# Four graph layers on one core: rows of layers 1 to 3 split in SBUF and turned by transposing DMAs in place of TensorE

**Profile.** The page is one execution under the profiler, slowest core; times in us unless marked ns, Lnnn a source line. Parts: engine busy times, 40 slices in busy tenths (PEclk is TensorE's granted clock), DMA queues, the critical chain, the costliest instruction groups (busy, mean ns, idle before and its releaser), DMA issues.

```text
span 2282.4 us, 42015 instructions
## 1 busy us (share of the span) xinstructions
PE 2201.4 (96%) x16753; PEld 1226.9 (54%) x16753; DVE 1661.9 (73%) x2827; ACT 1018.7 (45%) x1649; POOL 952.6 (42%) x1438
## 2 busy tenths in 40 slices
PE   7899999999999999999999999999999999999967
PEld 4455555555555555555555555555555555555534
DVE  4686777877677776777877687776777867677775
ACT  3544444444354534444444354534444444354433
POOL 4253444435354353444435354353434435354341
PEclk9899999999999999999999999999999999999988
DMA  5200000000000100000000000100001000000000
GB/s 171 93 1 19 20 11 29 1 29 11 19 20 1 38 2 19 20 10 29 2 28 11 20 20 1 38 1 19 20 6 33 1 24 15 19 20 1 19 1 19
DMA packets 26370, 49.13 MB, mean 22 GB/s; under 512 B 3520, under 2 KB 3520, under 8 KB 26176
## 3 DMA queue, kind: packets, MB, share of 16 engines
q1 hardware_dynamic: 26176, 46.45, 6.2%
HBM read 29.66 MB, written 16.78 MB: 20 GB/s over the span
## 4 chain that ended last, share of the span: by engine, by line
PE 80%; DVE 11%; ACT 4%; issue 2%; POOL 1%; DMA 0%; DVEq 0%; ACTq 0%; POOLq 0%; SPq 0%
PE bank_p L272 48%; PE bank_b L272 15%; DVE pt_lo L1091 4%; PE bank_s L440 4%; PE bank_b L330 2%; PE bank_w L448 2%; PE bank_b L374 2%; ACT pt_hi L730 2%; PE bank_w L461 2%; PE bank_b L356 1%; DVE bn L957 1%; PE bank_w L464 1%; DVE work L1112 1%; DVE x_late L1116 1%; PE bank_w L413 1%
## 5 line engine op out<-in xcount | busy, mean ns | idle before, releaser
L1349 POOL TENSOR_SCALAR var_eps<-mean_var 128x1 f32<-128x1 f32 x320 | 78.1, 244 | 805.9 <-DVE mean_var L960 802.7
L1367 POOL TENSOR_TENSOR work<-work,row_max 128x512 f32<-128x512 f32 x128 | 133.5, 1043 | 192.8 <-DVE row_max L1078 191.6
L1091 DVE SCALAR_TENSOR_TENSOR pt_lo<-bank_w,pt_hi 64x512 f16<-64x512 f32 x256 | 176.3, 689 | 40.5 <-ACT pt_hi L730 36.7
L1352 POOL TENSOR_TENSOR rstd<-var_eps,neg_half 128x1 f32<-128x1 f32 x320 | 190.3, 595 | 26.6
L272 PE MATMUL bank_p<-ht_a_hi,Q_hi 128*128 128x512 f16 x512 | 195.8, 382 | 3.6 <-DVE ht_a_lo L971 3.0
L1046 DVE SCALAR_TENSOR_TENSOR q_lo<-bank_p,bias_q,q_hi 64x512 f16<-64x512 f32 x128 | 95.5, 746 | 138.4 <-ACT q_hi L702 137.5
L272 PE MATMUL bank_p<-ht_a_hi,K_hi 128*128 128x512 f16 x512 | 194.2, 379 | 1.4 <-DVE q_lo L1049 1.0
L272 PE MATMUL bank_p<-ht_a_lo,Q_hi 128*128 128x512 f16 x512 | 195.6, 382 | 0.0
L272 PE MATMUL bank_p<-ht_a_hi,Q_lo 128*128 128x512 f16 x512 | 195.5, 382 | 0.0
L272 PE MATMUL bank_p<-V_hi,ht_a_hi 128*128 128x512 f16 x512 | 194.1, 379 | 0.0
L272 PE MATMUL bank_p<-ht_a_lo,K_hi 128*128 128x512 f16 x512 | 194.0, 379 | 0.0
(11 more groups left out here) (171 smaller groups left out, 6003.4 us busy)
## 6 DMA issues: line engine op xcount, KB each, us to landing
x_in<-in_x_dram SPq DMA_DIRECT2D x64, 256.0 KB, 2.6
out_dram<-x_late SPq DMA_DIRECT2D x64, 256.0 KB, 2.0
x_mid<-in_L_gnn_weight_dram SPq DMA_DIRECT2D x1, 1024.0 KB, 6.9
x_late<-in_L_gnn_Wq_dram SPq DMA_DIRECT2D x1, 1024.0 KB, 10.4
work<-in_L_gnn_Wk_dram SPq DMA_DIRECT2D x1, 1024.0 KB, 12.6
x_mid<-in_L_gnn_Wv_dram SPq DMA_DIRECT2D x1, 1024.0 KB, 10.6
x_late<-in_L_gnn_w_qkv_dram SPq DMA_DIRECT2D x1, 1024.0 KB, 5.0
work<-in_L_gnn_w_qkv_dram SPq DMA_DIRECT2D x1, 1024.0 KB, 7.3
```

Of the source, the lines that this page charges most:

```text
L1091: sub = dve.scalar_tensor_tensor(out=pt_lo[k, t % 2, :, k], scalar=PS, in1=pt_hi[k, t % 2, :, k], in0=bank_w[J_PT[t] % 2][k, :].rearrange( ...
L1352: pool.tensor_tensor(rstd[:, L, t:t + 1], var_eps[:, L, t:t + 1], neg_half[:, :], ALU.pow)\
L1367: pool.tensor_tensor(heads, heads, row_max[:, t, :].unsqueeze(2).broadcast_to((P, H, N)), ALU.subtract).then_inc(sub_ready[L], 1)
```

**Old kernel.**

| what | value |
|---|---|
| median of 3 runs | 2286.74 us (2286.67 to 2288.59) |
| the profiled execution | 2284.23 us, span 2282.4 us |
| TensorE (PE) busy | 2201.4 us, 96% |
| VectorE (DVE) busy | 1661.9 us, 73% |
| ScalarE (ACT) busy | 1018.7 us, 45% |
| GpSimd (POOL) busy | 952.6 us, 42% |
| mean granted TensorE clock | 0.989 of full speed |
| DMA | 49.13 MB, mean 22 GB/s |
| chain that ended last | PE 80%, DVE 11%, ACT 4% |

**Computes.**

```python
h = maximum(layernorm(x), 0); x = x + L0(h)   # norm_adj @ (h @ W0) + b0
h = maximum(layernorm(x), 0); x = x + L1(h)   # q, k, v = h @ Wq.T, h @ Wk.T, h @ Wv.T
                                              # rel = adj.T * (q @ k.T); rel /= norm(rel); rel @ v
h = maximum(layernorm(x), 0); x = x + L2(h)   # 8 heads, masked softmax attention, o = . @ w_proj + b_proj
                                              # o + layernorm(o) * gamma + beta
h = maximum(layernorm(x), 0); x = x + L3(h)   # 8 heads, biased q, k, v, masked softmax attention
```

**Patch.** ScalarE writes the ReLU of a tile twice: in fp32 into h32 (two buffers, now shared by all layers) and in fp16 into hs_hi (three buffers). VectorE subtracts the two in SBUF and writes hs_lo. SyncE then issues two transposing DMAs for each tile, 128 KB each, from hs_hi and hs_lo into ht_b or ht_a. TensorE's turns, and the copies out of their PSUM banks, are gone; the places of the low-half subtractions in VectorE's order stay as they were. Layer 0 keeps its product with the adjacency matrix.

```diff
-        h_b = sb("h_b", [P, 2, D], F32)
-        h_a = sb("h_a", [P, 2, D], F32)
+        h32 = sb("h32", [P, 2, D], F32)
+        hs_hi, hs_lo = (sb(f"hs_{s}", [P, 3, D], F16) for s in ("hi", "lo"))
...
+        rows_order = [(L, g, t) for n in range(GROUPS + 1) for L, g in ((0, n), (1, n), (3, n - 1), (2, n))
+                      if 0 <= g < GROUPS for t in range(NT)]
+        halves_order = [key for key in rows_order if key[0]]
...
+            def turn_rows(L, g):
+
+                hi, lo, done = (ht_b_hi, ht_b_lo, turned_b) if L == 1 else (ht_a_hi, ht_a_lo, turned_a)
+                for t in range(NT):
+                    n = half_at[L, g, t]
+                    sp.wait_ge(half_lo, n + 1)
+                    if L == 2 and g > 0:
+                        sp.wait_ge(p_done, NPJ * (g - 1) + J_V[3] + t + 1)
+                    for dst, src in ((hi, hs_hi), (lo, hs_lo)):
+                        sp.dma_start_transpose(dst[:, :, t * P:(t + 1) * P], src[:, n % 3, :]).then_inc(done[t], 16)
...
+            turn_rows(2, 0)
+            for g in range(1, GROUPS):
+                if g > 1:
+                    store_rows(g - 2)
+                turn_rows(1, g)
+                turn_rows(3, g - 1)
+                if g + 1 < GROUPS:
+                    load_rows(g + 1)
+                turn_rows(2, g)
...
-            def turn1(g, t):
-                dst = b_bank(g, J_T1 + t)
-                pe.wait_ge(h_ready[1], 4 * g + t + 1)
-                for c in range(NC):
-                    mm = pe.transpose(dst[:, c * P:(c + 1) * P], h_b[:, t % 2, c * P:(c + 1) * P], ident[:, :])
-                mm.then_inc(b_done, 1)
-
             def query1(g, c):
                 dst = b_bank(g, J_M1 + c)
                 if c == 0:
-                    pe.wait_ge(b_lo, NB * g + J_T1 + NT)
+                    for t in range(NT):
+                        pe.wait_ge(turned_b[t], turned_at(1, g))
...
-            def turn(L, g, t):
-                dst = w_bank(w_turned(L, g) + t, t)
-                pe.wait_ge(h_ready[L], 4 * g + t + 1)
-                for c in range(NC):
-                    mm = pe.transpose(dst[:, c * P:(c + 1) * P], h_a[:, t % 2, c * P:(c + 1) * P], ident[:, :])
-                mm.then_inc(w_done, 1)
-
             def query(L, g, c):
                 dst = p_bank(g, J_Q[L] + c)
                 if c == 0:
-                    pe.wait_ge(w_lo_s, w_turned(L, g) + NT)
+                    for t in range(NT):
+                        pe.wait_ge(turned_a[t], turned_at(L, g))
...
+            def row_free(n):
+
+                if n >= 2:
+                    L, g, t = rows_order[n - 2]
+                    if L == 0:
+                        act.wait_ge(b_done, NB * g + J_ADJ + t + 1)
+                    else:
+                        act.wait_ge(half_lo, half_at[L, g, t] + 1)
...
+            def relu(L, src, g, t):
+                n, m = row_at[L, g, t], half_at[L, g, t]
                 act.wait_ge(nbias_ready[L], 4 * g + t + 1)
...
+                row_free(n)
+                act.activation(h32[:, n % 2, :], src[:, t, :], ACT.Relu, bias=nbias[:, L, t:t + 1],
+                               scale=rstd[:, L, t:t + 1])
+                if m >= 3:
+                    L3, g3, t3 = halves_order[m - 3]
+                    act.wait_ge((turned_b if L3 == 1 else turned_a)[t3], turned_at(L3, g3))
+                act.activation(hs_hi[:, m % 3, :], src[:, t, :], ACT.Relu, bias=nbias[:, L, t:t + 1],
+                               scale=rstd[:, L, t:t + 1]).then_inc(half_hi, 1)
...
-            def turn_hi(L, g, t):
-                act.wait_ge(w_done, w_turned(L, g) + t + 1)
-                act.activation(tile_cols(ht_a_hi, t), chunks(bank_w[t % 2]), ACT.Copy).then_inc(w_hi_s, 1)
...
-            def turn_lo(L, g, t):
-                dve.wait_ge(w_hi_s, w_turned_hi(L, g) + t + 1)
-                lo(tile_cols(ht_a_lo, t), chunks(bank_w[t % 2]), tile_cols(ht_a_hi, t), w_lo_s)
...
+            def rows_lo(L, g, t):
+                n, m = row_at[L, g, t], half_at[L, g, t]
+                dve.wait_ge(half_hi, m + 1)
+                lo(hs_lo[:, m % 3, :], h32[:, n % 2, :], hs_hi[:, m % 3, :], half_lo)
```

More of the change, by code:

```diff
@@ L120, in gnn_kernel @@
         bank_b = [bank("bank_b0"), bank("bank_b1")]
[L123 to L126, removed]
+        NB, NPJ, NW, NS = 22, 28, 16, 8
+        NB_HI, NP_HI, NW_HI = 12, 24, 12
+        J_ADJ, J_PROJ0, J_M1 = 0, 4, 8
+        J_REL, J_SSQ, J_V1, J_OUT1 = 13, 15, (12, 14, 16, 17), 18
         J_Q = {2: 0, 3: 16}
@@ L139, in is_group, with turned_at @@
             return isinstance(g, int) and g == number
[L141 to L145, removed]
         def w_attended(L, g):
[L149 to L155, removed]
-        def w_attended_hi(L, g):
-            return NW_HI * g + (4 if L == 2 else 16 if is_group(g, GROUPS - 1) else 20)
+            return NW * g + (0 if L == 2 else 8)
+        def w_attended_hi(L, g):
+            return NW_HI * g + (0 if L == 2 else 8)
+        rows_order = [(L, g, t) for n in range(GROUPS + 1) for L, g in ((0, n), (1, n), (3, n - 1), (2, n))
+                      if 0 <= g < GROUPS for t in range(NT)]
+        halves_order = [key for key in rows_order if key[0]]
+        row_at = {key: n for n, key in enumerate(rows_order)}
+        half_at = {key: n for n, key in enumerate(halves_order)}
+        def turned_at(L, g):
+            return 32 * (g + 1 if L == 1 else 2 * g + (1 if L == 2 else 2))
         bias0_in, small_in, col_in, adj_in = (sem(n) for n in ("bias0_in", "small_in", "col_in", "adj_in"))
@@ L182, in gnn_kernel @@
         nbias_ready = [sem(f"nbias_ready{i}") for i in range(4)]
-        h_ready = [sem(f"h_ready{i}") for i in range(4)]
+        h0_ready, half_hi, half_lo = sem("h0_ready"), sem("half_hi"), sem("half_lo")
+        turned_b, turned_a = ([sem(f"turned_{n}{t}") for t in range(NT)] for n in "ba")
         xb0_ready = sem("xb0_ready")
@@ L247, in _ @@
                     sp.dma_start(bias0[:, :], b0.partition_broadcast(P)).then_inc(bias0_in, 16)
+                if n == 3:
+                    turn_rows(1, 0)
                 if n == 2:
@@ L255, in _ @@
             load_rows(1)
-            for g in range(2, GROUPS):
-                load_rows(g)
-                store_rows(g - 2)
+            turn_rows(2, 0)
[7 more added lines that the diff above has]
+                turn_rows(2, g)
             store_rows(GROUPS - 2)
+            turn_rows(3, GROUPS - 1)
             store_rows(GROUPS - 1)
@@ L327, in adj0 @@
                 dst = b_bank(g, J_ADJ + t)
-                pe.wait_ge(h_ready[0], 4 * g + t + 1)
+                pe.wait_ge(h0_ready, 4 * g + t + 1)
+                h = h32[:, row_at[0, g, t] % 2, :]
                 for c in range(NC):
-                    mm = pe.matmul(dst[:, c * P:(c + 1) * P], h_b[:, t % 2, c * P:(c + 1) * P], adj_norm_t[:, :],
+                    mm = pe.matmul(dst[:, c * P:(c + 1) * P], h[:, c * P:(c + 1) * P], adj_norm_t[:, :],
                                    start=(c == 0), stop=(c == NC - 1), skip_group_check=True)
@@ L518, in body @@
                     turn_weights(2, ga, 3)
-                if b:
-                    turn1(gb, 0)
-                if a:
                     project2(ga, 0)
                     attend(2, ga, 2)
-                if b:
-                    turn1(gb, 1)
                 if first:
@@ L532, in body @@
                     multiply_m1(1)
-                if b:
-                    turn1(gb, 2)
                 if a:
                     project2(ga, 2)
-                if b:
-                    turn1(gb, 3)
                 if first:
@@ L547, in body @@
                 if b:
-                    for t in range(3):
+                    for t in range(4):
                         query1(gb, t)
[L550 to L555, removed]
                 if first:
@@ L559, in body @@
                     value1(gb, 0)
-                if a:
-                    turn(3, ga, 2)
-                if b:
                     relation1(gb)
-                if a:
-                    turn(3, ga, 3)
-                if b:
                     value1(gb, 1)
@@ L594, in body @@
                         value(3, ga, t)
[L595 to L598, removed]
                 if a:
@@ L640, in set_up_done @@
                 act.wait_ge(blocks_zero, 1)
-            def relu(L, src, h, t, g, free_sem, free_at):
-                act.wait_ge(nbias_ready[L], 4 * g + t + 1)
[L645 to L651, removed]
+            def row_free(n):
[5 more added lines that the diff above has]
+                        act.wait_ge(half_lo, half_at[L, g, t] + 1)
@@ new lines, in relu0 @@
+            def relu0(g, t):
+                n = row_at[0, g, t]
+                act.wait_ge(nbias_ready[0], 4 * g + t + 1)
+                row_free(n)
+                act.activation(h32[:, n % 2, :], x_in[:, t, :], ACT.Relu, bias=nbias[:, 0, t:t + 1],
```

(64 more changed lines are left out.)

**Outcome.** The edit cost 17.0% of the run time.

The changed kernel took 2676.39 us (median of 4 runs, 2674.67 to 2677.60), the kernel before 2287.57 us beside it: 1.170 times as long, 95% interval 1.168 to 1.172, or 389 us more. The profiled execution had a span of 2672.9 us.

A forecast was written before the change was run, and what follows sets the result against it. TensorE was taken to set the pace, held by a nearly unpausing VectorE ahead of three queries per group. Waits less saved turns, 3L - 3.5 = 8.5 us a group, about 128 us over 15 groups, gave 2415 us, range 2310 to 2540.

The forecast's parts named there:

- the terms of its sum: Waits added ahead of query1, query of layer 3 and query of layer 2: L - 0.1, L - 1.85, L - 0.55, less 1.0 us.
- turns saved ahead of query1 and query of layer 3: At these two places, removing turns from TensorE was said to help little, since VectorE's order fixes them.
- The 1.0 us a group: Ahead of query of layer 2, two turns removed from TensorE were said to save 1.0 us.
- the landing time in layer 1: Ahead of query1, last subtraction to landing of the last pair, L, taken as 4.0 us; query1 later by L - 0.1.
- the same 4.0 us for layers 3 and 2: L of 4.0 us at both queries, making them later by L - 1.85 in layer 3 and L - 0.55 in layer 2.
- the place of layer 2's last subtraction: Ahead of query of layer 2, the subtraction was taken to end at 912.84, with the query before at 913.39.
- the third buffer of halves: ScalarE waiting for this buffer was said to make the loss more; no size was given.
- the price of that subtraction: VectorE's subtraction was priced at 0.68 us, added behind relation1 in layer 3 to end at 865.75.
- 8.5 us a group: Sum over the three queries, 3L - 3.5 with L of 4.0 us; about 128 us over 15 overlapped groups.

**Why the prediction had the direction right and the size a third of it.**

**The main cause.** The change put the landing of the last transposed tile in front of three queries in each of 16 groups: the first products of layers 1, 3 and 2, which need all four tiles of their layer turned. With that wait alone taken away (the products read fixed operands, the DMAs still ran) the kernel took 2402 us in place of 2676: 274 of the 389 us lost, which includes the slower clock behind those waits. Taking away further causes one after another gave 36 us for two more fp32 buffers and one more pair of halves (2367 us), and 35 us for keeping TensorE busy in the wait that was left ahead of query of layer 2 (2332 us); 47 us above the kernel before remained. The prediction had this cause, and so the direction; the terms of its sum were too few and too small.

**Right: the turns were worth nothing on TensorE.** The prediction said that turns saved ahead of query1 and query of layer 3 help little, since VectorE's order fixes those places. With three of the four transposes of every turn removed from the kernel before, it took 2286.0 us against 2284.9 us. An engine that was busy 96% of the span got 47 us of work less and returned it as waits for VectorE and ScalarE. The 1.0 us a group that the prediction still granted for two turns ahead of query of layer 2 was hardly there either: the stretch from query of layer 3 to query of layer 2 went from 45.79 to 45.56 us, and the kernel as a whole gained nothing.

**Right, in part by luck: the landing time in layer 1.** The prediction took 4.0 us from the last subtraction to the landing of a pair, as two landings of 2.0 us one behind the other. In layer 1 the pair had landed 3.73 us behind the subtraction, and query1 began 3.87 us behind it. The parts were others than assumed: 1.19 us to issue the first of the two, then 2.48 us until the second had landed. That they come near 4.0 is luck.

**Failed: the same 4.0 us for layers 3 and 2.** The prediction priced one pair on an idle queue. A pair keeps SyncE issuing for about 2.5 us, and in those layers the ends of the last two subtractions lie closer together than that (1.2 us in layer 3, 0.6 us in layer 2), so the last pair queued behind the one before: 5.29 us from the last subtraction to the query in layer 3, 5.88 us in layer 2.

**Failed: the place of layer 2's last subtraction.** The prediction left it where it was, and left the waits for a buffer out of its sum: it named only ScalarE waiting for the third buffer of halves. That wait came to 3.1 us in all; the buffers that ran out were the two of fp32 rows. Sharing them, ScalarE's next pass waits for a subtraction that stands late in VectorE's order (170.5 us in all), and the exponential and the copy of value stand behind that pass. Layer 2's last subtraction ended 45.24 us behind the start of query of layer 3 before and 50.14 us after (medians). With matmuls run inside the waits, so without the slower clock, it was 48.45 us; with the landings out and four buffers 46.91 us. Four buffers gave 44 us of the whole with the landings in place and 36 us without them.

**Failed: the price of that subtraction.** The prediction took VectorE's subtraction to cost 0.68 us as before. It now reads two operands from SBUF, where it read one of them from PSUM before and took at most 0.69 us. Now 45 of the 192, three of layer 2's four in each of 15 groups, took 1.20 us (the part behind the end of the operation before is 1.12 us), and the mean over all is 802 ns; each of the 45 began while GpSimd ran one of its 1.04 us operations on work. By an estimate from these times that is 3 x 0.52 or some 1.6 us a group of VectorE's time; it was not taken out alone. The Trainium skill, "SBUF — State Buffer", section "Who interferes with whom", says that a VectorE instruction with two SBUF inputs contends with a GpSimd instruction that reads SBUF. The trace agrees: 0.68 to 0.69 us with GpSimd idle, 1.20 us when GpSimd's operation had begun first. The transposing DMAs were not the reason: with one in flight and GpSimd idle, 41 subtractions took no longer than 0.69 us.

**Failed: a term was missing, the clock.** After TensorE had stood idle for 4.7, 3.5 and 11.0 us ahead of query1, query of layer 3 and query of layer 2, its granted clock was 0.50, the 1.2 GHz level, from the restart on or, behind the shortest wait, from the fourth product; the 12 first products took 5.29, 4.44 and 4.07 us instead of 2.59. With matmuls of no use run inside the waits and everything else as it was, 88 us came back (2588 us). The prediction had counted a wait at its own length, but each cost 1.5 to 2.7 us more. This is the largest single term that it lacked.

**In sum.** The forecast was 8.5 us a group. Measured were 7.4 us more from query of layer 2 to query1, 7.6 from there to query of layer 3 and 10.25 from there to query of layer 2, 25.25 us in all. Adding to the forecast's terms the queueing of pairs (1.3 + 1.9), the 1.0 us granted for turns, the clock (88 / 15 = 5.9) and the buffers (44 / 15 = 2.9) gives 21.5. These terms were measured apart, so their sum is an estimate. The 3.75 us left over are not shown by a run of their own; they are near the 3 us a group that stay open below.

**What stays open.** The last 47 us, 3 us a group, were left when the landings were out, four buffers in and the last wait filled. They lie between query1 and query of layer 3 (23.18 us against 21.18 in the kernel before) and between query of layer 3 and query of layer 2 (46.97 against 45.79). The traces suggest ScalarE's second pass, which delays the copies of query1 and value1 (with the landings out, four buffers and the last wait filled, TensorE's waits for vb_lo and k_lo, which follow those copies, came to 56.5 us, 5 us in the kernel before), and the slower subtractions; neither was taken out alone, so this is not shown.

**What to carry to other kernels.**

A new wait on the in-order path costs whatever of its length has no slack in front of it, however small its share of a DMA queue: 384 transposes moved 50 MB, on a queue whose packets took 15% of the DMA engines' span, and their landings, with the slower clock behind them, cost 274 us. Before work is moved off the busiest engine, find out what the engine would do with the free time: cut that work to a quarter in place, and if the time does not move, as here (2286.0 against 2284.9 us), something else is the bound. Give a wait of some microseconds on TensorE its length and the slower restart behind it, and price the last two transfers of a burst, not one.

**What the runs showed of the hardware.**

A transposing DMA of 128 x 512 fp16 (128 KB) from SBUF to SBUF mostly took SyncE 1.19 to 1.27 us to issue, and landed 2.4 to 2.5 us after its issue began (medians; 4.3 us at most). That is later than a plain store of 256 KB to memory, at 2.0 us.

After an idle stretch of 3.5 us TensorE's granted clock fell to half in the fourth product behind the restart; after 4.7 and 11.0 us it was at half from the first product on. In the kernel that ran matmuls inside the waits the mean granted clock was 0.990, over 2588.9 us.

A subtraction on VectorE with both operands in SBUF took 0.68 to 0.69 us with GpSimd idle and 1.20 us when it began behind the start of a 1.04 us operation of GpSimd on SBUF; with one operand in PSUM, in the kernel before, it took at most 0.69 us beside the same operations.
